# Three extra TensorE products of the identity per step, in steps 6 to 11 of the second batch's cross attention

**Trace summary.** How to read it: one execution, slowest core, us unless ns; L and a number is a source line. 1 busy time by engine, 2 the same in 40 slices (tenths; PEclk the granted TensorE clock), 3 DMA queues, 4 the chain that set the end, 5 groups by cost and what they waited for, 6 DMA issues and landing times.

```text
span 210.8 us, 4532 instructions; the slowest of 8 cores (209.5 to 210.8 us)
## 1 busy us (share of the span) xinstructions
PE 195.8 (93%) x1484; PEld 152.0 (72%) x1484; DVE 159.3 (76%) x406; ACT 137.8 (65%) x414; POOL 128.3 (61%) x217
## 2 busy tenths in 40 slices
PE   8998999999999999999999989699977999989884
PEld 8876377766876688787877769478655676868773
DVE  2189967997999427977646898656979849799995
ACT  2103446676467776788679789986999676666660
POOL 1166567789669437755754797767999738106400
PEclk9999999999999999999999999999998599999999
DMA  5886852575023294100000084000000000000002
GB/s 139 179 280 161 210 133 50 140 203 136 0 72 87 51 299 123 53 2 0 3 0 0 5 258 145 3 2 3 0 0 0 5 0 0 3 0 2 3 0 100
DMA packets 13063, 15.01 MB, mean 71 GB/s; under 512 B 2672, under 2 KB 9584, under 8 KB 13040
## 3 DMA queue, kind: packets, MB, share of 16 engines
q1 hardware_dynamic: 12848, 14.46, 25.1%
q10 hardware_dynamic: 192, 0.26, 0.4%
HBM read 10.00 MB, written 0.52 MB: 50 GB/s over the span
## 4 chain that ended last, share of the span: by engine, by line
PE 61%; DVE 16%; POOL 7%; ACT 6%; DMA 4%; issue 4%; SPq 1%; DVEq 0%; POOLq 0%; ACTq 0%
PE turned L732 5%; PE score L718 4%; PE y L748 4%; PE out_bank L638 4%; POOL x_prob L999 4%; PE turned L1324 4%; DMA s_tables<-rope 4%; PE pair L683 4%; PE out_bank L640 3%; PE out_bank L639 3%; PE out_bank L683 3%; DVE f_act_out L1795 2%; PE y L1340 2%; PE pair L718 2%; PE pair L1231 2%
## 5 line engine op out<-in xcount | busy, mean ns | idle before, releaser
L999 POOL TENSOR_SCALAR x_prob<-x_prob,x_rden 128x256 f32<-128x256 f32 x64 | 31.9, 511 | 16.0 <-DVE x_rden L1188 16.0
L383 POOL TENSOR_TENSOR s_rotated<-s_straight,s_crossed 128x512 f32<-128x512 f32 x16 | 20.9, 1305 | 13.5 <-DVE s_crossed L544 13.3
L397 POOL TENSOR_SCALAR s_prob<-s_prob,s_rden 128x128 f32<-128x128 f32 x32 | 19.9, 621 | 13.5 <-DVE s_rden L579 13.3
L1324 PE MATMUL turned<-ident,x_prob 128*128 128x128 f32 x128 | 21.5, 295 | 3.5 <-POOL x_prob L999 1.9
L1096 ACT ACTIVATE x_prob<-score,x_nmax 128x256 f32<-128x256 f32 x44 | 20.9, 492 | 4.4 <-DVE x_nmax L1183 4.4
L1324 PEld LDWEIGHTS turned<-ident,x_prob 128*128 128x128 f32 x128 | 14.2, 145 | 10.3 <-POOL x_prob L999 5.4
L573 DVE TENSOR_REDUCE s_nmax<-score 128x1 f32<-128x128 f32 (+1 forms) x42 | 12.8, 346 | 5.0 <-PE score L721 4.9
L1183 DVE TENSOR_REDUCE x_nmax<-score 128x2 f32<-128x512 f32 x22 | 14.9, 678 | 1.6 <-PE pair L1308 1.6
L732 PE MATMUL turned<-ident,s_prob 128*128 128x128 f32 x96 | 15.3, 273 | 0.4 <-ACT s_prob_t L453 0.4
L399 POOL TENSOR_SCALAR s_prob<-s_prob,s_rden 128x256 f32<-128x256 f32 x32 | 15.2, 477 | 0.0
L459 ACT ACTIVATE s_prob<-score,s_nmax 128x128 f32<-128x128 f32 x21 | 7.8, 373 | 11.1 <-DVE s_nmax L573 11.1
(11 more groups left out here) (244 smaller groups left out, 674.3 us busy)
## 6 DMA issues: line engine op xcount, KB each, us to landing
s_kq<-s_rotated SPq DMA_DIRECT2D x60, 64.0 KB, 2.1
s_wqk<-a_w_qk SPq DMA_DIRECT2D x8, 256.0 KB, 6.5
f_w_in<-f_w SPq DMA_DIRECT2D x2, 1024.0 KB, 7.2
s_wv<-a_w_v SPq DMA_DIRECT2D x2, 512.0 KB, 7.0
x<-x SPq DMA_DIRECT2D x2, 256.0 KB, 4.8
x<-a_w_o SPq DMA_DIRECT2D x1, 512.0 KB, 4.0
s_stage<-a_w_o SPq DMA_DIRECT2D x1, 512.0 KB, 7.4
x_prob<-c_w_k SPq DMA_DIRECT2D x1, 512.0 KB, 3.5
```

The costliest lines, as they stand in the source:

```text
L383: nc.gpsimd.tensor_tensor(rotated[:, g % 2, :, n % 2, :], straight[:, n % 2, :, :], crossed[:, n % 2, :, :], ALU.add).then_inc(rotated_don ...
L397: nc.gpsimd.tensor_scalar(pr[:, 0:P], pr[:, 0:P], rden[:, h % 4, 0:1], 1.0, ALU.mult, ALU.mult)
L999: last = nc.gpsimd.tensor_scalar(pr, pr, rden[:, h % 4, q:q + 1], 1.0, ALU.mult, ALU.mult)
L1324: last = nc.tensor.transpose(t_bank[h % 2][:, T * k + P * q:T * k + P * q + P], prob[:, h % 4, T * q + P * k:T * q + P * k + P], ident[:, :])
```

**Timings so far.**

| | us |
|---|---|
| median of 3 runs | 213.27 (213.16 to 213.7) |
| the profiled execution's own time | 213.06 |
| its span, slowest core | 210.8 |
| spans of cores 0 to 7 | 210.5, 209.5, 209.7, 210.8, 209.9, 210.7, 210.0, 210.8 |
| TensorE busy | 195.8 (93% of the span) |
| VectorE busy | 159.3 (76%) |
| ScalarE busy | 137.8 (65%) |
| GpSimd busy | 128.3 (61%) |

**Task.**

```
x = x + self_attention(layernorm(x))            # 16 heads of 64, rotary, causal
x = x + cross_attention(layernorm(x), context)  # 16 heads of 16
x = x + feed_forward(layernorm(x))              # 256 -> 1024 -> 256, quantised, with a
                                                # depthwise convolution over tokens and silu

# cross attention, per batch and head
Q, K, V = x Wq' + bq, ctx Wk' + bk, ctx Wv' + bv
out     = softmax(Q K' / 4) V   ->   concat heads   ->   Wo' + bo
```

**Patch.** A new function of the cross attention's tensor part gives `times` products of the 128x128 identity by itself into the bank `pj` (`pair`), behind a wait for the copy of the second batch's values. It is called with 3 at the head of steps 6 to 11 of the second batch, ahead of everything that TensorE does in the step. Nothing else changes.

```diff
+        def keep_busy(times):
+
+            pe.wait_ge(v_done.sem, v_done.after(B, 0))
+            for _ in range(times):
+                mm(pj[:, 0:P], ident[:, :], ident[:, :], start=True, stop=True)
+
...
-        return step, drain
+        return step, drain, keep_busy
...
-            x_step, x_drain = cross.tensor(pe)
+            x_step, x_drain, x_keep_busy = cross.tensor(pe)
...
                     if b == LAST and h == 0:
                         sums_read()
+                    if b == LAST and 6 <= h < 12:
+                        x_keep_busy(3)
                     x_step(b, h, b == 0, True, b < LAST)
```

**Forecast.** Bound: cores whose TensorE clock fell, ending at 210.8. Without falls, core 6 ends last: 210.0 plus 0.05 shift, plus 2.26 around the span, 212.3; half the profiled execution's difference from the median makes 212.4 us, range 211.9 to 214.3.

**Outcome.** Change in run time: -0.48%.

The changed kernel takes 212.41 us (median of 20 runs, 212.15 to 213.94), the kernel before 213.57 (median of 20 runs, 213.16 to 214.17). The ratio is 0.9952, with a 95% interval of 0.9938 to 0.9966: faster by 0.5%, 1.16 us, against the 0.87 forecast from the first three runs of before. The profiled execution took 212.2 us with a span of 210.0.

A forecast was written before the change was run, and what follows sets the result against it.

The forecast's parts named there:

- The price of a product: TensorE's queue: three products, six records, take 0.67 us; six steps make 18 products, 4.0 us.
- The cover: Steps 6 to 13 on core 6: TensorE's idle time takes in the products, leaving a shift of 0.05 us.
- Who waits: ScalarE and VectorE keep their times although TensorE's blocks shift; at most some 0.1 us for one exponential.
- the second mark: Values of four heads near 178 us; the first mark is the scores of step 3. Interval forecast: 27.7 us.
- The new wait: Products' wait for ScalarE's copy of the second batch's values: met by at least 0.3 us, cost 0.
- The price of a fall: Some 7 us at 1.2 GHz cost core 3 2.00 us between the marks; without it, it ends at 208.8.
- The step that missed: Products in steps 6 to 11 keep every core's clock up, removing 2.0 us from cores 0, 3, 5 and 7.
- The term that was too small: Gain of 0.9 us from a 213.27 median before; slowest core's lead of 0.8 over the latest unfallen one.
- the fall that stays: Rival, 15%: a core still falls near 161.4 us with the products in its way; 214.8 us.
- The fall that moves: Rival, 10%: the clock falls a little later, behind step 11, where no products are; 213.1 to 213.3 us.
- Uncovered products: Rival, 15%: other engines' times shift with TensorE's, core 6 ends at 210.75; 213.0 us, no change.
- A third clock: Rival, 1%: peak current limit, 13/16 clock for the die once three cores run dense matmuls; 216.2 us.

The follow-up runs named there:

- e2: Changed kernel with six products per step in place of three in steps 6 to 11: 215.88 us, ratio 1.0089 to the kernel before.
- e10: Changed kernel with one product at the head of step 10 alone: 213.48 us, ratio 0.9981 to the kernel before.
- e11: Changed kernel with one product in each of steps 9 and 10, plus three at the head of step 14 of the first batch: 212.40 us.
- e4: Changed kernel with the three products only in steps 6 and 7: no undisturbed execution, so no time; 21 of 46 cores had the 7 us fall.
- e3: Changed kernel with six transposes of the identity per step in place of three products: 212.30 us, ratio 0.9927 to the kernel before.
- e12: The changed kernel run again, unedited: 212.51 us, ratio 0.9951 to the kernel before.
- e1: Changed kernel with one product per step in place of three in steps 6 to 11: 212.36 us, ratio 0.9921 to the kernel before.
- e5: Changed kernel with the three products only in steps 9 and 10: 212.19 us, ratio 0.994 to the kernel before.
- e6: Changed kernel with one product in each of steps 9 and 10, two in all: 212.20 us, ratio 0.9933 to the kernel before.
- e9: Changed kernel with two transposes of the identity in each of steps 9 and 10 only, replacing all products: two undisturbed executions, 212.24 and 213.39 us.

**Why the prediction was right, and where not.**

- *The price of a product*: 0.67 us for three was right: steps 8 and 9 hold two blocks in 0.61 + 0.07 us of room, and the scores of step 9 are later by 0.67.
- *The cover*: 0.05 us was forecast on the path, 0.00 was measured, and e2 came out at 31.26 against 31.4. The shifts on the way were put too high: 0.73, 0.56 and 0.40 forecast in steps 9, 10 and 11, 0.67, 0.33 and 0.21 measured (from mark to block, core 1 against core 6 before). The cause is the overlap behind transposes, taken as 0 for safety: the products there start 0.17 us before the transposes' noted end (153.48 + 0.66 against 153.97). A smaller error stands against it: the overlap of 0.16 was read where transposes follow the products, and where scores follow it is 0.06 (160.31 + 0.83 against 161.08). As the rest went into the slack before step 13, nothing of it reached the end.
- *Who waits*: whatever the other engines took over from the shifts was made good before the second mark; the interval is the same to 0.04 us on all eight cores.
- *The new wait*: no idle is noted before the first products at 153.97.
- *The price of a fall*: 2.0 us from mark to mark; core 0 after, which passes the first mark at 148.85, ends at 208.9; 208.8 was forecast for core 3, which passed it at 148.83.
- *The step that missed*: "I take it that no core falls." For the 7 us fall it held, 0 of 242 cores. But 12 of the 26 undisturbed executions of the changed kernel have a core with a short fall, in the traced one in step 14 of the first batch, and they take some 0.7 us longer than the others. The sum had 212.3 for a clean execution (212.23 measured) and 0.1 for the difference between the profiled execution and the median; the measured median of 212.41 is reached by other means, since it mixes clean executions and those with a short fall. That it agrees with the forecast of 212.4 to 0.01 is luck.
- *The term that was too small*: before. 213.27, the median of three runs, stood for a kernel that takes 213.57 over 20, and the lead of the slowest core was read from one execution, 0.8 us, where 1.3 to 1.5 is usual (211.3 or 211.5 against 210.0). The prediction gave the variation between executions to chance, with the Trainium skill (TensorE: Matmul & The Clock Gate, Part 1), by which the moment of the decision isn't tied to the kernel's start. Which cores fall does change with each execution, from one to seven of the eight. But it goes with how early a core is, counted from its own first instruction: by that rule early and late cores would fall alike, and here they don't. The prediction's picture of a late core that falls and sets the time, 211.5, fits few of them: 175 of the 210 fallen cores end below 211.5.
- *The rivals*: the fall that stays did not come with three products, and is what e10 shows on 22% of cores. The fall that moves came in e11. Uncovered products came only with six, e2. A third clock exists, 0.81 on core 6 in the trace of e4, but it is granted there from 15 us on, long before any of the products, and the kernel before has such cores as well, so it is not the products' doing.

What stays open: why an early core falls and one that is some 0.7 us later in the same work does not; no experiment set a core's offset. Nor does the busy share of a stretch tell where a fall comes. On core 3 before, TensorE was busy 3.53 of 5 us from 135 to 140, less than the 3.79 ahead of its fall, and the clock stayed at 1.00:

```profile
135.00:140.00 5.00, 3.53 (x32) 3.21 (x31) 3.17 (x8) 5.00 (x16) 1.82 (x5) 1.00 0.00 2
```

Of the five short falls that a trace caught, three lie in step 14 of the first batch (e3, e10, e12) and two in the second batch (e10, e11). What decides the number of those in step 14 isn't settled: late short falls are 18 of 242 cores of the changed kernel, 14 of 438 before, and 0 of 150 in e1, e5 and e6.

**What to carry to other kernels.**

Look at the mean clock of every core, not only of the slowest, and over more than one execution: a kernel whose TensorE waits in many short gaps can lose its clock on some cores in every execution, and the slowest core is then one of those, as in all 38 of before. Where the order of work shows long records behind a gap, put idle work of TensorE ahead of that gap, and no more than the gap holds: add up the idle times between that place and the next slack, as beyond it each product costs its full 0.22 us. Two products in steps 9 and 10 did what eighteen did over six steps, but for a 7 us fall on 1 core of 40; six in steps 6 and 7 did nothing. The whole of it is 0.5% of the time.

**What the runs showed of the hardware.**

- Transposes of the identity held off the 7 us fall as well as products: 0 of 98 cores with the 7 us fall (e3 and e9) against 48% without filler. The Trainium skill (TensorE: Matmul & The Clock Gate, Part 4) says that transposes do not count as the engine's work in the same way. By that, e9 would have left the falls; the measurement decides against it in this kernel.
- The dose is small and the effect steep: 0.22 us of extra work in step 10 took the falls from 48% to 22% of the cores, another 0.22 in step 9 to 1 of 40.
- Falls have two lengths, some 7 us (mean clock 0.984) and some half of it (0.992; 137.5 to 141.5 in the trace of e12), both to the level of 1.2 GHz (0.50 of the full clock). Between the marks the long one cost 2.0 us; the short one of e11, on core 4, cost 1.3 (28.96 against 27.69).
